# A q product in plain float32 on two 64-column tiles, in place of three float32r passes

**Trace summary.** How to read it: one execution, slowest core, us unless ns; L and a number is a source line. 1 busy time by engine, 2 the same in 40 slices (tenths; PEclk the granted TensorE clock), 3 DMA queues, 4 the chain that set the end, 5 groups by cost and what they waited for, 6 DMA issues and landing times.

```text
span 847.0 us, 26414 instructions
## 1 busy us (share of the span) xinstructions
PE 809.3 (96%) x10504; PEld 682.8 (81%) x10504; DVE 684.2 (81%) x1026; ACT 545.2 (64%) x1142; POOL 617.7 (73%) x587
## 2 busy tenths in 40 slices
PE   3889999999999999999999999999999999999795
PEld 3667888888888888888888888888888888888674
DVE  5788888888788888788888878888878888887856
ACT  5556666677666667667666766666776666675343
POOL 4688787777778777778777777877777887776831
PEclk9999999999999999999999999999999999999999
DMA  8444443444443454453345444335444334534401
GB/s 239 136 139 135 129 132 114 149 157 139 152 130 118 111 161 140 151 154 110 113 138 160 135 152 134 113 110 161 143 148 155 114 116 129 161 112 130 136 14 75
DMA packets 58597, 113.16 MB, mean 134 GB/s; under 512 B 15936, under 2 KB 32320, under 8 KB 58560
## 3 DMA queue, kind: packets, MB, share of 16 engines
q1 hardware_dynamic: 58064, 111.86, 43.4%
q10 hardware_dynamic: 496, 0.79, 0.4%
HBM read 54.41 MB, written 33.03 MB: 103 GB/s over the span
## 4 chain that ended last, share of the span: by engine, by line
PE 89%; DVE 5%; POOL 2%; ACT 1%; DMA 1%; issue 1%; SPq 0%; ACTq 0%; DVEq 0%; POOLq 0%
PE ps L1253 20%; PE ps L1190 20%; PE ps L1233 10%; PE ps L1219 7%; PE ps L1266 7%; PE ps L1135 7%; PE ps L1201 5%; PE ps L1173 5%; PE ps L1159 5%; PE ps L1280 4%; DMA x_tok<-in_L_attn_x_dram 1%; DVE k_col L835 0%; DVE v_col L835 0%; DVE h_ffn L1043 0%; POOL v_col L466 0%
## 5 line engine op out<-in xcount | busy, mean ns | idle before, releaser
L674 ACT ACTIVATE h_ffn<-s_ffn,b_col,w_col 128x256 f32<-128x256 f32 x244 | 126.7, 590 | 4.8 <-issue 2.1
L511 POOL TENSOR_TENSOR prob<-prob,p_rsum 128x512 f32<-128x512 f32 x64 | 66.6, 1061 | 84.8 <-DVE p_rsum L892 84.8
L717 ACT ACTIVATE g_parts<-ps,b_col 64x128 fp32r<-64x128 f32 x62 | 22.5, 362 | 140.4 <-PE ps L1219 139.7
L520 POOL TENSOR_TENSOR oT_lo<-o_heads,oT_hi 128x512 fp32r<-128x512 f32 x60 | 76.6, 1300 | 42.2 <-ACT oT_hi L622 42.2
L835 DVE STREAM_TRANSPOSE k_col<-ps 128x512 f32<-128x512 f32 x64 | 64.0, 1078 | 24.3 <-PE ps L1233 24.3
L466 POOL TENSOR_TENSOR q_col<-q_col,bq_col 128x1024 f32<-128x1024 f32 x32 | 77.2, 2413 | 5.4 <-DVE q_col L835 5.4
L466 POOL TENSOR_TENSOR k_col<-k_col,bk_col 128x1024 f32<-128x1024 f32 x32 | 77.5, 2421 | 0.6 <-DVE k_col L835 0.6
L466 POOL TENSOR_TENSOR v_col<-v_col,bv_col 128x1024 f32<-128x1024 f32 x32 | 77.1, 2409 | 0.4 <-DVE v_col L835 0.4
L529 POOL TENSOR_TENSOR x_res<-x_res,bo_row 128x1024 f32<-128x1024 f32 x32 | 76.9, 2402 | 0.0
L537 POOL TENSOR_TENSOR x1b<-x,bo_row 128x1024 f32<-128x1024 f32 x31 | 74.0, 2388 | 0.0
L1190 PE MATMUL ps<-wq_hi,xT_hi 128*128 128x512 f32 x256 | 72.0, 403 | 0.1
(11 more groups left out here) (155 smaller groups left out, 2131.8 us busy)
## 6 DMA issues: line engine op xcount, KB each, us to landing
x_tok<-in_L_attn_x_dram SPq DMA_DIRECT2D x32, 512.0 KB, 4.3
x_res<-in_L_attn_x_dram SPq DMA_DIRECT2D x32, 512.0 KB, 5.0
k_diag<-k_col SPq DMA_DIRECT2D x126, 128.0 KB, 2.4
o_dram<-o_quad SPq DMA_DIRECT2D x31, 512.0 KB, 2.7
o_heads<-o_dram SPq DMA_DIRECT2D x124, 128.0 KB, 3.0
out_dram<-out_tok SPq DMA_DIRECT2D x31, 512.0 KB, 3.4
p_diag<-pT SPq DMA_DIRECT2D x248, 32.0 KB, 1.9
h_ffn<-in_L_attn_Wq_dram SPq DMA_DIRECT2D x1, 1024.0 KB, 9.3
```

The lines of the kernel that those rows point to most:

```text
L511: nc.gpsimd.tensor_tensor(prob[:, t], prob[:, t], p_rsum[:, t, :].unsqueeze(2).to_broadcast([P, QUAD * R, H]), ALU.mult).then_inc(p_ready, 1)
L520: nc.gpsimd.tensor_tensor(of_tile(oT[LO], t), o_heads[:, :, :, t, :], of_tile(oT[HI], t).bitcast(F32), ALU.subtract).then_inc(oT_split, 1)
L674: last = nc.scalar.activation(h_sb[:, n, :], s_sb[:, :], ACT.Relu, bias=b1_col[:, n:n + 1], scale=w1_col[:, n:n + 1])
```

**Starting point.**

| what | value |
|---|---|
| time, median of 2 runs | 850.04 us (849.76 to 850.32) |
| the profiled execution's own time | 848.84 us |
| its span | 847.0 us |
| TensorE matmul busy | 809.3 us (96%) |
| TensorE weight load busy | 682.8 us (81%) |
| VectorE, ScalarE, GpSimd busy | 684.2, 545.2, 617.7 us |
| mean granted TensorE clock | 0.996 |
| chain that ended last, by engine | PE 89%, DVE 5%, POOL 2% |
| its share on the q product, L1190 | 20% |

**Reference program.**

```python
q  = layernorm(x) @ Wq + bq                        # 512 -> 512, 16 heads of 32
kv = (layernorm(x) @ Wdown + bdown) @ Wup + bup    # 512 -> 128 -> 1024, gives k and v
q, k = apply_rope(q), apply_rope(k)
att = softmax(einsum('bthd,btgd->bthg', q, k) / sqrt(32))   # heads against heads, within a token
x  = x + einsum('bthg,btgd->bthd', att, v) @ Wout + bout
s  = layernorm(x) @ Win + bin_                     # 512 -> 64
h  = relu(s[..., None] * W1 + b1)                  # 64 x 16
g  = einsum('btmh,mh->btm', h, W2) + b2
x  = x + g @ Wout2 + bout2                         # 64 -> 512
```

**Patch.** The q weights stay in plain float32 as they come from memory, with no hi and lo parts. ScalarE copies each half of the transposed input from PSUM to a plain float32 tensor `xT_full`, and makes `xT[HI]` from that copy for the latent product, which stays in three passes. The q product of a tile of 128 tokens is two products of 64 tokens for each of the four chunks of the contraction, with outputs on PSUM partitions 0 to 63 and 64 to 127 of the same bank. It waits for the copy and no longer for the split.

```diff
-        wq = [sb(f"wq_{n}", [P, KC, D], F32R) for n in ("hi", "lo")]
+        wq = sb("wq", [P, KC, D])
...
+        xT_full = sb("xT_full", [P, KC, TOK])
...
-            weight_in(2, wq_raw, Wq.rearrange("(c p) n -> p c n", p=P))
+            weight_in(2, wq[:, :, :], Wq.rearrange("(c p) n -> p c n", p=P))
...
+            def copy_xT(b):
+
+                for i in range(2):
+                    full = xT_full[:, 2 * i:2 * i + 2].rearrange("p c t -> p (c t)")
+                    wait_half(act, xT_done, b, i)
+                    nc.scalar.copy(full, ps[:, BANK_XT + i, :]).then_inc(xT_copied, 1)
+                    wait_half(act, xT_copied, b, i)
+                    nc.scalar.copy(xT[HI][:, 2 * i:2 * i + 2].rearrange("p c t -> p (c t)"), full).then_inc(xT_hi, 1)
+
...
                 if live(s + 1):
-                    copy_hi(s + 1, xT_done, xT[HI], xT_hi, BANK_XT)
+                    copy_xT(s + 1)
...
             def q_product(b, t):
 
-                weights(b, W_Q)
+                if isinstance(b, int) and b == 0:
+                    pe.wait_ge(weights_in[2], 16)
+                wait_block(pe, xT_copied, 2, b)
                 if live(b - 1):
                     wait_half(s_centered, b - 1, t)
-                tok = slice(P * t, P * t + P)
-                for n, (a, w) in enumerate(PASSES):
-                    for c in range(KC):
-                        last = nc.tensor.matmul(ps[:, BANK_S + t, :], xT[a][:, c, tok], wq[w][:, c, :],
-                                                start=(n + c == 0), stop=(n == 2 and c == KC - 1))
+                for c in range(KC):
+                    for half in range(2):
+                        tok = slice(P * t + HALF * half, P * t + HALF * half + HALF)
+                        last = nc.tensor.matmul(ps[HALF * half:HALF * half + HALF, BANK_S + t, :], xT_full[:, c, tok],
+                                                wq[:, c, :], start=(c == 0), stop=(c == KC - 1))
                 last.then_inc(q_done, 1)
```

More of the change, by code:

```diff
@@ L146, in preln_block @@
         out_tok = [sb(f"out_tok{i}", [P, TILES, D]) for i in range(2)]
-        wq_raw = h_ffn[:, :, :].rearrange("p i t -> p (i t)").rearrange("p (c n) -> p c n", c=KC)
         wo_raw = [half[:, :, :, :, :].rearrange("p q c t d -> p (q c t d)").rearrange("p (c n) -> p c n", c=2)
@@ L202, in preln_block @@
         xT_hi = sem("xT_hi")
+        xT_copied = sem("xT_copied")
         xT_split = sem("xT_split")
@@ L430, in weight_parts @@
             return [(wd[part][:, :, :], wd_raw[:, :, :]), (wk[part][:, :, :], wu_raw[:, :, 0, :]),
-                    (wv[part][:, :, :], wu_raw[:, :, 1, :]), (wq[part][:, :, :], wq_raw[:, :, :]),
+                    (wv[part][:, :, :], wu_raw[:, :, 1, :]),
                     (wo[part][:, 0:2, :], wo_raw[0]), (wo[part][:, 2:4, :], wo_raw[1]),
@@ L434, in weight_parts @@
                     (w2o[part][:, :], w2_raw[:, :])]
-        WEIGHT_OF = (0, 1, 1, 2, 3, 3, 4, 5)
-        W_D, W_K, W_V, W_Q, W_O, W_I, W_2 = 1, 2, 3, 4, 6, 7, 8
+        WEIGHT_OF = (0, 1, 1, 3, 3, 4, 5)
+        W_D, W_K, W_V, W_O, W_I, W_2 = 1, 2, 3, 5, 6, 7
         @block.gpsimd
@@ L727, in first_step @@
                 ln1_apply(1, 1)
-                copy_hi(1, xT_done, xT[HI], xT_hi, BANK_XT)
+                copy_xT(1)
                 act.wait_ge(diag_zeroed, 2)
@@ L749, in step @@
                 if at(s, 1):
-                    weights_high(W_Q, W_2)
+                    weights_high(W_V, W_2)
                 if at(s, 3):
@@ L812, in _ @@
             ln1_of_first_block()
-            copy_hi(0, xT_done, xT[HI], xT_hi, BANK_XT)
-            weights_high(W_V, W_Q)
+            copy_xT(0)
             run_steps(act, first_step, step, TAIL)
@@ L974, in step_one @@
                 split_lo(2, xT_hi, xT[HI], xT[LO], xT_split, BANK_XT)
-                weights_low(W_Q, W_O)
+                weights_low(W_V, W_O)
             def step(s, par):
@@ L1116, in _ @@
             split_lo(0, xT_hi, xT[HI], xT[LO], xT_split, BANK_XT)
-            weights_low(W_V, W_Q)
             run_steps(dve, first_step, step, TAIL)
```

**Estimate beforehand.** The prediction took TensorE, busy for 96% of the span, as the bound. Adding 52 us for the q product, with ScalarE's copies covered and 1 to 2 us saved at the start, gave about 900 us, range 880 to 922.

**Outcome.** Run time went up by 9.2%.

| what | before | after |
|---|---|---|
| median time, us | 850.04 (849.76 to 850.32) | 928.06 (927.3 to 928.82) |
| ratio, with its 95% interval | | 1.0918 (1.0871 to 1.0965) |
| span of the profiled execution, us | 847.0 | 927.0 |
| one block in the middle of the run, us | 24.98 | 27.375 |

The change costs 78 us. The time of a block is the mean distance between the starts of two output products over 24 blocks in the middle of the trace. 2.39 us a block, 32 times, would be 76 of the 78 us, so one middle block holds nearly all that has to be explained.

A forecast was written before the change was run, and what follows sets the result against it.

The forecast's parts named there:

- the doubling: Hidden sums on TensorE: 16 source products a block, 32 instructions in the trace, so each plain float32 product runs as two.
- 0.445 us for a slot of 512 columns: q product on TensorE: time assumed for two 64-column tiles side by side, from an expected 0.42 to 0.48 us.
- 52 us for the q product: TensorE: half a q product takes 3.56 us in place of 2.74, +0.82 us, 64 times, all on the path.
- only the q product's own time was summed: TensorE in a middle block: groups stand back to back; only the q product's +52 us was counted on the path.
- "off the path" for ScalarE: One more 512-column copy per half, some 0.5 us, covered by head outputs, second feed-forward product and scores.
- The way to the other side: q product not doubled, like 32-column head outputs, or hidden sums weight-load bound: near 790 us; over 2% faster given 0.15.
- The other half of that way: Short slots of the hidden sums bound by weight loads, not columns; half a q product then some 1.8 us, near 790.
- The saving of 1 to 2 us at the start: Start of the kernel: the query weights need no split, which saves 1 to 2 us.

**Why the direction was right and the size wrong.**

**The main cause: each plain float32 product runs as two instructions at about two float32r columns' time each.** The kernel took 928.06 us in place of 850.04; about 900 had been forecast. A plain product of 512 columns costs 2 x 0.4275 = 0.855 us on TensorE, alone at full width or side by side with another on tiles, against 0.2285 us for a float32r pass, which is 3.7 times as much. Two 64-column products side by side use the same time as one full-width product, so the 16 half-width products of a block, like 8 at full width, are 16 slots (a slot is one instruction, or two side by side on tiles) of 0.4275 us, 6.84 us, in place of 24 passes of 0.2285 us, 5.48 us. With this alone, the q product in plain float32 at full width, reading ScalarE's single copy, the kernel took 894.26 us, and a block grew from 24.98 to 26.36 us: 1.38 us a block, 44 of the 78 us. The Trainium skill says in "FP8 and Floating Point Precision", section "TensorE Precision Notes", that true FP32 takes four passes through the array. The measured factor of 3.7 is near that; the runs show two instructions a product, and not the passes within them.

**The columns, by point.** The prediction read the doubling from the hidden sums, which have this form and run on TensorE as twice the instructions of the source. That was right: 1024 instructions for 512 products. It took 0.445 us for a slot of 512 columns; 0.4275 was measured. Its 52 us for the q product came close to the q groups' own growth, 3.58 us each where the two halves of a block had taken 2.74 and 2.85 us, some 50 us in all. That closeness is in part luck: a fixed 0.16 us of each stretch of tiles had been taken for columns.

**The step that failed first: only the q product's own time was summed, and the groups around it were put at nothing.** A stretch of tiles between full-width groups costs about 0.10 us in the group ahead of it and 0.11 us in the group behind it, and the 0.16 us within, which lie in its first and last slots (0.48 and 0.53 us where the others take 0.43). Two stretches a block made a block 0.69 us longer: 928.06 us with the tiles against 903.2 us with the same plain product at full width, 25 of the 78 us. Cutting one stretch in two cost 0.38 us a block with tiles and 0.01 us at full width, which puts the cost on the tiles and not on the change of format alone; float32r products on tiles were not tried. The kernel before already showed the outer part around its own tiles. In both traces the last float32r group ahead of the hidden sums takes 1.01 us (439.96 - 438.95 before, 459.74 - 458.73 after) where the one before it takes 0.91, and the first float32r product behind the head outputs takes 0.34 us where the next takes 0.23. The Trainium skill says in "TensorEngine Tiling (Array Packing)", section "Tiling Modes", that changing the tiling mode drains TensorE; a cost at both edges of each stretch, 0.38 us together, agrees with that, though no run shows the drain itself. The two groups ahead of the hidden sums, which start at 439.96, in the kernel before:

```profile
438.04 1.07 PE L1253 MATMUL ps<-wo_lo,oT_hi 128*128 128x512 f32 x4
438.95 1.08 PE L1253 MATMUL ps<-wo_hi,oT_lo 128*128 128x512 f32 x4
```

**The step that failed next: "off the path" for ScalarE.** The prediction held that head outputs, second feed-forward product and scores would cover the extra copies, and asked only whether the latent product would wait for them; it did not. But in ScalarE's program, behind the copies, stand the square sums, the copy of the head outputs and the second layer norm, whose transposes follow the latent product on TensorE. In the trace before, the layer norm was done at 446.27 + 1.53 = 447.80 us, and TensorE came to its transposes at 448.79:

```profile
446.27 1.53 ACT L628 ACTIVATE out_tok<-x,shift,rstd 128x512 f32<-128x512 f32 x2
448.79 1.04 PE L1135 MATMUL ps<-ident,out_tok 128*128 128x128 f32 x8
```

Two extra copies of some 0.6 us took that microsecond up. A block lost 0.32 us, of which 0.22 are TensorE's wait, the chain that ended last went by ScalarE for 16% of the span in place of 1%, and with a single copy, which q reads too, the kernel took 914.44 us in place of 928.06.

**The way to the other side did not exist.** The prediction held that 32-column head outputs are not doubled. Their source has 32 products a block and the trace 64 instructions; the loop bounds had been misread. With the q product on four 32-column tiles the kernel took 927.36 us, and the trace had twice the source's products again. The other half of that way, that weight loads and not columns bound the hidden sums, fell too: a slot of 128 columns took 0.119 us there, and one of 512 columns 0.4275 us, 3.6 times as much for four times the columns.

**The sum.** Columns 1.38, tiles 0.69 and copies 0.32 us make the 2.39 us by which a middle block grew from 24.98 to 27.375 us; times 32 that is 76 of the 78 us. In total times they are 44, 25 and 9 us when the second copy is added before the tiles (894.26, 903.2, 928.06 us), and 44, 20 and 14 us when the tiles are added first (894.26, 914.44, 928.06 us). In the forecast's own terms, its sum of about 900 us had the 50 us of the q groups, and lacked, in the middle blocks, 0.32 us a block of copies (10 us) and about 0.5 us a block that the groups next to the q product grew by (16 us). The saving of 1 to 2 us at the start did not show. The first latent product starts at 14.02 us in place of 14.04, and the start grew longer instead: the first output product starts at 73.34 us in place of 60.84, which is 5 us more than three blocks' growth. A part of that is a lower granted clock there (last section) and a wait of 2.95 us for VectorE; how it divides was not tried.

**What to carry to other kernels.**

Count the instructions of a product form in the trace against the loop bounds of the source, worked out to numbers, before giving it a price: here the 8 plain float32 products of a block, or 16 on half-width tiles, cost more than 24 float32r passes. Array tiles side by side don't make a product that fills the array cheaper, and each stretch of them among full-width groups has a price at its two edges, 0.38 us here, of which the neighbours of an existing stretch show some 0.2 in advance. When work is added to an engine with idle time, follow its order to the next result that the bounding engine waits for, not just to the one that the change touches.

**What the runs showed of the hardware that was not expected.**

Going from full-width products to array tiles and back costs 0.38 us a stretch, all of it at the two edges: about 0.10 us in the group ahead, 0.05 in the first slot, 0.10 in the last and 0.11 in the group behind. In contrast, going between float32r and plain float32 at full width costs nothing that shows (26.69 against 26.68 us a block with one stretch more). Float32r products on tiles were not tried. Two and four tiles side by side take the same time for the same rows and columns, 3.58 and 3.57 us a half, though four need twice the instructions.

The granted clock can make a longer product longer still at the start. The windows of the trace after (start and end us, width, busy us and instructions of TensorE, its weight loads, VectorE, ScalarE and GpSimd, granted clock, DMA share, GB/s):

```profile
30.00:52.00 22.00, 15.88 (x189) 8.15 (x188) 15.14 (x21) 12.13 (x26) 10.18 (x10) 0.92 0.35 94
52.00:62.00 10.00, 6.32 (x214) 5.49 (x215) 8.73 (x8) 5.44 (x11) 8.81 (x6) 1.00 0.04 9
62.00:71.00 9.00, 9.00 (x34) 5.07 (x31) 5.05 (x8) 4.41 (x10) 7.00 (x9) 0.81 0.72 237
```

After a stretch in which TensorE was busy for 6.32 of 10 us, the granted clock was 0.81 of full speed, a mix of the levels of 2.4 and 1.2 GHz. The third block's q product, both halves without a break, took 8.89 us in it from start to start; with ScalarE making one copy a half in place of two, TensorE was busy for 8.67 of those 10 us, the clock behind them was 1.00, and it took 7.28. What the drop hangs on was not tried.
